# The opening of an audio tower kernel, reordered: constants on ScalarE's queue, samples ahead of the patch weights

## The chip, the cores and the metric

The kernel runs on one core of a Trainium2 chip. The metric is the device time of one execution in microseconds (us). TensorE is called PE below, VectorE DVE, ScalarE ACT, GpSimd POOL, and SyncE SP.

## What is computed

The reference takes x of 64 sequences x 256 samples x 128 features in float32 and does three things in a row. Cut to what matters:

```python
patches = x[:, idx, :]                       # 31 patches of 16 samples, stride 8
h = layernorm(einsum('bnk,dk->bnd', patches, W) + b) * gamma + beta      # d = 192

# a selective state space block on layernorm(h): norm, @ W_in (192 x 902), causal convolution of 4 taps,
# silu, recurrence over 31 steps with decay exp(dt * -exp(A_log)), gate, rms norm * rms_w, @ W_out (384 x 192)
h = h + block(layernorm(h), ...)

# three experts, each sequence sent to its best one by softmax(mean(x) @ Wg.T)
h = h + where(expert chosen, gelu(x @ W1 + b1) @ W2 + b2, 0) * score
```

## The kernel before, in words

The kernel has two stages. Stage one runs over eight groups g of eight sequences; a group has two tiles j of four sequences (124 rows). The loop is a software pipeline: body(g) embeds group g (`embed`), does the first half of the state space block for group g-1, the second half for g-2, and writes rows of g-3. Bodies 0 to 3 or so are unrolled, the middle ones are a hardware loop. Stage two runs the experts over 18 gathered tiles. Each engine has its own program, written out in order by hand; engines wait for one another on semaphores, and nothing reorders the work within an engine.

Weights and activations are held as a high part (float32r) and a low part, the rest. PE transposes the raw data into PSUM banks, ACT copies the high part out (`high`), DVE subtracts to get the low part (`low`). The patch weights `WT` are made so too: `wtraw` comes in two halves c (96 output columns each, 768 KB each); PE transposes half 0 and then half 1 into banks 0 to 7, ACT writes the high parts of two taps at a time, DVE the low parts.

The opening before, ahead of body 0:

- SP issues every transfer: both halves of `wtraw`, samples `xraw` of tiles 0 and 1 (512 KB each), `wiraw` (the raw W_in, 676.5 KB), then 17 transfers of constants that count on one semaphore `c_const`: five broadcasts to 124 rows (`tokb`, `gamma`, `beta`, `dtb`, `alog`), `woraw` (the raw W_out, 288 KB), and eleven small ones, of runs of 4 to 16 bytes (`lnw` to `WgT`). After that comes the load of tile 2's samples.
- PE transposes the weights as they land, then `turn_x(0, 0, 0)` and `turn_x(1, 1, 0)` transpose the samples of tiles 0 and 1 through banks 0 and 1. Body 0 follows: `embed(0, 0)`, `turn_x(2, 0, 1)`, `embed(1, 1)`, `turn_x(3, 1, 1)`. A `turn_x` may overwrite bank h only when DVE's `low` of the tile before has read it (`v_xl`).
- ACT does `WT`, `high(0, 0)`, the high part of W_in (`WIh`), `high(1, 1)`, `WDT`, and after `c_const` the exponential `expa`.
- DVE does `WT`, `low(0, 0)`, the low part of W_in (`WIl`), waits for all 17 constants, does `alogc`, three `WO` (W_out times rms_w), `rate`, and only then body 0, whose first piece is `low(1, 1)`.

Inside body 0 DVE does, in this order: `low(1, 1)`, `embedding(0, 0)` (bias added from PSUM, statistics), `low(2, 0)`, `norm_a(0, 0)`, `statistics_b(0, 0)`, `norm_b(0, 0)`, `embedding(0, 1)`, `norm_a(0, 1)`. POOL does the roots and the scaling in between (`root_a`, `scale`, `root_b`). In body 1 DVE goes on with `statistics_b(0, 1)` and `norm_b(0, 1)`, and PE needs both tiles' result for `turn_norms(0)`. There is one bank `bE` for all embeddings: `embed(k)` starts when DVE has read `embed(k - 1)` out.

Of the kernel before, what the change touches and what calls it, by code (L numbers as in the profile page):

```python
# [67 lines left out]
def audio_tower(nc, x, tok_W, tok_b, tok_gamma, tok_beta, ln_w, ln_b, W_in, conv_w, conv_b, dt_bias,  # L68
# [36 lines left out]
    with ctx:  # L105
# [98 lines left out]
        woraw = sb("woraw", [128, NC, DM], stack=raw)  # L204
# [65 lines left out]

        c_const = sem("c_const")
# [85 lines left out]
        CONSTS = 17  # L357
# [343 lines left out]
        def _(sp):  # L701
# [6 lines left out]

            for c in range(2):
                sp.dma_start(wtraw[:, c, :], tok_W[c * DH:(c + 1) * DH, :]).then_inc(c_wt[c], 16)  # L710
            load_x(0, 0)
            load_x(1, 1)
            sp.dma_start(wiraw[:, :, :], W_in.rearrange("(c p) k -> p c k", p=DH)).then_inc(c_wi, 16)
            for dst, src in ((tokb, tok_b), (gamma, tok_gamma), (beta, tok_beta), (dtb, dt_bias),
                             (alog, A_log)):
                sp.dma_start(dst[:, :], src.partition_broadcast(T)).then_inc(c_const, 16)  # L716
            sp.dma_start(woraw[:, :, :], W_out.rearrange("(c p) d -> p c d", p=128)).then_inc(c_const, 16)
            with nc.allow_non_contiguous_dma(reason="small constants by partition"):
                sp.dma_start(lnw[:, :], ln_w.rearrange("(c p) -> p c", p=DH)).then_inc(c_const, 16)
# [28 lines left out]
            def body(g):  # L748
# [28 lines left out]
        def _(pool):  # L777
# [24 lines left out]
            raw_weights_read(pool)  # L802

# [111 lines left out]
        def _(act):  # L915
            ac = nc.scalar

            for r in range(PL // 2):
                act.wait_ge(t_wt, r + 1)
                ac.activation(WT[:, 2 * r:2 * r + 2, 0:DM],  # L920
                              bank[r][:, 0:2 * DM].rearrange("p (t d) -> p t d", t=2),
                              ACT.Copy).then_inc(a_wt, 1)
# [5 lines left out]

            def add_skip(q, j):
# [5 lines left out]
            def body(g):  # L935
# [665 lines left out]
```

## Time and profile before

| | us |
|---|---|
| median of 3 executions | 416.71 (416.68 to 418.02) |
| profiled execution, first to last instruction | 415.6 |
| PE busy | 334.2 (80%) |
| DVE busy | 260.9 (63%) |
| POOL busy | 192.6 (46%) |
| ACT busy | 173.1 (42%) |

The profiled execution's own time beyond its span isn't listed; the median of the runs stands 1.1 us above the span, which is what lies around the first and the last instruction. PE is the busiest engine, but a share over 415.6 us says little of the first 40 us, where the change is: there the order of the waits counts. The page shows that stretch in its first four columns of 10.4 us.

### The profile page before, as it was taken

The page shows a single profiled execution, that of the slowest core. Times are in us where ns is not written, and L with a number is a line of the kernel's source. Part 1 is how long each engine was busy: PE and PEld are TensorE (multiplying, and loading weights), DVE is VectorE, ACT ScalarE, POOL GpSimd, SP SyncE. Part 2 cuts the span into 40 slices and gives each one's busy share as a digit, 9 for nine tenths or more (in the row PEclk, how much of TensorE's full clock was granted, in tenths as well). Part 3 has the DMA queues.
Part 4 walks back from the last instruction along what each step waited for, and adds up shares of the span by engine and source line. Part 5 has one row for each costly group of instructions (what it writes and reads, how often), then busy time and mean ns, then how long its engine had stood idle before and what let it go on. Part 6 is the DMA issues. An engine that isn't in the chain of part 4 may idle for free.

```text
span 415.6 us, 8178 instructions
## 1 busy us (share of the span) xinstructions
PE 334.2 (80%) x2236; PEld 313.9 (76%) x2237; DVE 260.9 (63%) x776; ACT 173.1 (42%) x373; POOL 192.6 (46%) x353
## 2 busy tenths in 40 slices
PE   3829879969979969969979979963308999899991
PEld 3829769959969959959969959953208988888981
DVE  0634678877977977977976877162514655566542
ACT  1611575644653653654553736210004444344430
POOL 2005354554654653663663481131055466666543
PEclk9968998978979979979969955556557999999998
DMA  8633050050050050040020000000011111111100
GB/s 227 150 103 101 3 164 3 6 160 1 25 159 5 24 158 4 21 158 4 20 58 7 20 4 24 0 9 11 18 46 29 30 38 35 34 31 30 26 16 22
DMA packets 16617, 20.62 MB, mean 50 GB/s; under 512 B 7047, under 2 KB 12821, under 8 KB 16397
## 3 DMA queue, kind: packets, MB, share of 16 engines
q1 hardware_dynamic: 12556, 17.15, 13.9%
q0 software_dynamic: 4032, 3.12, 3.2%
q8 instruction: 14, 0.23, 0.2%
q14 instruction: 15, 0.11, 0.1%
HBM read 16.83 MB, written 3.25 MB: 48 GB/s over the span
## 4 chain that ended last, share of the span: by engine, by line
PE 39%; DVE 17%; issue 14%; POOL 12%; DMA 9%; SPq 5%; ACT 2%; POOLq 1%; DVEq 1%; ACTq 0%
PE bank L1403 8%; DMA hid<-hrow 5%; DVE acc L1245 5%; PE bank L613 4%; PE bank L1401 3%; PE bank L1455 3%; PE bank L643 3%; PE bank L1473 3%; PE bank L1494 2%; POOL rows L426 2%; SPq L716 2%; DMA rows<-hid,idg 2%; PE bank L1480 2%; PE bank L1430 2%; POOL rs L833 2%
## 5 line engine op out<-in xcount | busy, mean ns | idle before, releaser
L1403 PE MATMUL bank<-WT,xTh 128*124 128x384 f32 x256 | 87.4, 396 | 0.1
L1401 PE MATMUL bank<-WT,xTl 128*124 128x192 f32 x240 | 65.4, 273 | 0.0
L1245 DVE SCALAR_TENSOR_TENSOR acc<-taps,cw,acc 128x240 f32<-128x240 f32 (+2 forms) x96 | 52.4, 545 | 5.9 <-ACT acc L980 5.9
L1403 PEld LDWEIGHTS bank<-WT,xTh 128*124 128x124 f32 x256 | 53.6, 209 | 0.3 <-issue 0.3
L1401 PEld LDWEIGHTS bank<-WT,xTl 128*124 128x124 f32 x240 | 50.8, 212 | 0.0
L643 PE MATMUL bank<-W2s,hTh 128*124 x108 | 34.2, 365 | 6.9 <-DVE hTl L577 6.7
L1455 PE MATMUL bank<-xnh,WIh 96*128 96x248 f32 x112 | 33.3, 298 | 0.0
L1455 PE MATMUL bank<-xnl,WIh 96*128 96x248 f32 x112 | 33.0, 295 | 0.0
L1455 PE MATMUL bank<-xnh,WIl 96*128 96x248 f32 x112 | 33.0, 295 | 0.0
L426 POOL DMA_INDIRECT rows<-hid,idg x18 | 25.8, 1432 | 12.3 <-issue 12.3
L437 POOL DMA_INDIRECT out<-res,ids x18 | 24.6, 1366 | 13.6 <-issue 13.6
L472 ACT ACTIVATE hTh<-bank 128x372 fp32r<-128x372 f32 x36 | 15.3, 478 | 33.7 <-PE bank L656 33.7
L613 PE MATMUL bank<-W1h,bTh 96*124 x72 | 28.0, 389 | 0.4 <-issue 0.4
L643 PEld LDWEIGHTS bank<-W2s,hTh 128*124 128x124 f32 x108 | 19.9, 185 | 10.4 <-issue 10.2
L1385 PE MATMUL bank<-ident,xraw 128*128 128x128 f32 x128 | 19.0, 295 | 9.1 <-DVE xTl L1065 9.1
L457 ACT ACTIVATE hg<-bank 124x384 f32<-124x384 f32 x36 | 17.7, 490 | 20.0 <-PE bank L613 20.0
L567 DVE TENSOR_SCALAR bb<-rows 124x192 f32<-124x192 f32 x18 | 8.5, 472 | 27.3 <-DMA rows<-hid,idg 27.2
L613 PE MATMUL bank<-W1h,bTl 96*124 x72 | 25.0, 347 | 0.0
L613 PE MATMUL bank<-W1l,bTh 96*124 x72 | 24.9, 346 | 0.0
L636 PE MATMUL bank<-W2s,hTl 128*124 x108 | 24.6, 255 | 0.0
L1385 PEld LDWEIGHTS bank<-ident,xraw 128*128 128x128 f32 x128 | 15.8, 155 | 10.8 <-DMA xraw<-in_x 7.9
L1455 PEld LDWEIGHTS bank<-xnl,WIh 96*128 96x128 f32 x112 | 23.2, 207 | 0.0
(194 smaller groups left out, 888.2 us busy)
## 6 DMA issues: line engine op xcount, KB each, us to landing
xraw<-in_x SPq DMA_DIRECT2D x16, 512.0 KB, 5.3
w1raw<-in_L_ffn_W SPq DMA_DIRECT2D x6, 288.0 KB
w2raw<-in_L_ffn_W SPq DMA_DIRECT2D x6, 288.0 KB, 3.5
wtraw<-in_L_tok_W SPq DMA_DIRECT2D x2, 768.0 KB, 7.0
hid<-hrow SPq DMA_DIRECT2D x16, 94.0 KB
wiraw<-in_L_attn_W_in SPq DMA_DIRECT2D x1, 676.5 KB, 11.4
CT<-BC SPq DMA_DIRECT2D x8, 62.0 KB, 4.0
woraw<-in_L_attn_W_out SPq DMA_DIRECT2D x1, 288.0 KB
```

The source lines that it names most:

```text
L426: gp.indirect_dma_start(out=rows[:, p, :], out_offset=None, in_=hid, in_offset=bass.IndirectOffsetOnAxis(ap=idg[:, p:p + 1], axis=0), boun ...
L437: gp.indirect_dma_start(out=out_rows, out_offset=bass.IndirectOffsetOnAxis(ap=ids[:, p:p + 1], axis=0), in_=res[:, p, :], in_offset=None, ...
L457: ac.activation(hg[:, par, f * FH:(f + 1) * FH], eU[f][0:T, 0:FH], ACT.Gelu)\
L472: ac.activation(hTh[:, p, f * HT:(f + 1) * HT], eH[f][:, 0:HT], ACT.Copy)\
L613: last = te.matmul(eU[f][0:T, 0:FH], a[0:k, par, c * T:(c + 1) * T], b[0:k, w], start=(n == 0), stop=(n == 5))
L636: te.matmul(eD[p][0:T, DM:2 * DM], hTl[:, p, c * T:(c + 1) * T], W2s[:, ds(e_down * FC + c, 1), 0:DM].rearrange("p a d -> p (a d)"), start ...
L643: last = te.matmul(eD[p][0:T, 0:2 * DM], hTh[:, p, c * T:(c + 1) * T], W2s[:, ds(e_down * FC + c, 1), :].rearrange("p a d -> p (a d)"), st ...
L1245: st.did(ve.scalar_tensor_tensor(a[:, :, back * SB:T], p[:, :, 0:T - back * SB], cw[:, i, TAPS - 1 - back:TAPS - back], a[:, :, back * SB: ...
L1385: last = te.transpose(bT[h][:, r * 128:(r + 1) * 128], xraw[:, j, (4 * h + r) * F:(4 * h + r + 1) * F], ident[:, :])
L1401: te.matmul(bE[0:T, DM:2 * DM], lo[:, t % ST, w], WT[:, t, 0:DM], start=False, stop=False, skip_group_check=True)
L1403: last = te.matmul(bE[0:T, 0:2 * DM], hi[:, t % ST, w], WT[:, t, :], start=(t == 0), stop=(t == PL - 1), skip_group_check=True)
L1455: last = te.matmul(bIn[i][:, 0:T2], w[:, c, col:col + 128], a[:, c, :], start=(n == 0), stop=(n == 5))
```

## The change

The 17 constant transfers move from SP's queue to ACT's, ahead of all of ACT's other work. The three that the embedding needs (`tokb`, `gamma`, `beta`) get a semaphore of their own, `c_tok`, for which DVE and POOL wait ahead of body 0; `c_const` counts the other 14. W_out now lands in `w2raw`, so SP's first `load_experts` waits for `WO`. On SP the samples of tile 0 go ahead of the patch weights.

PE turns the samples of tile 0 first. The patch weights follow, in banks `WBANK = (2, 0, 1, 3, 4, 5, 6, 7)`: pair r = 1 and r = 2 of the weights use the banks 0 and 1 in which the samples were turned, so they wait for DVE's `low(0, 0)`. `embed(0, 0)` waits tap by tap for the split of the weights and not for all of it, and `turn_x(1, 1, 0)` stands after its tap 9. ACT does `high(0, 0)` ahead of `WT`, DVE `low(0, 0)` ahead of `WT`. `WIh`, `WDT`, `expa` on ACT and `alogc`, `WIl`, `WO`, `rate` on DVE move into body 0.

```diff
@@ SP
+            load_x(0, 0)
             for c in range(2):
                 sp.dma_start(wtraw[:, c, :], tok_W[c * DH:(c + 1) * DH, :]).then_inc(c_wt[c], 16)
-            load_x(0, 0)
             load_x(1, 1)
             sp.dma_start(wiraw[:, :, :], W_in.rearrange("(c p) k -> p c k", p=DH)).then_inc(c_wi, 16)
-            for dst, src in ((tokb, tok_b), (gamma, tok_gamma), (beta, tok_beta), (dtb, dt_bias),
-                             (alog, A_log)):
...
                 if piece(g - 1):
+                    if isinstance(g, int) and g == 1:
+                        sp.wait_ge(v_wo, NC)
                     need(sp, p_w1, 2 * (g - 1))
                     load_experts(g - 1)
@@ ACT
+            for dst, src in ((tokb, tok_b), (gamma, tok_gamma), (beta, tok_beta)):
+                act.dma_start(dst[:, :], src.partition_broadcast(T)).then_inc(c_tok, 16)
+            for dst, src in ((dtb, dt_bias), (alog, A_log)):
+                act.dma_start(dst[:, :], src.partition_broadcast(T)).then_inc(c_const, 16)
+            act.dma_start(w2raw[:, :, :], W_out.rearrange("(c p) d -> p c d", p=128)).then_inc(c_const, 16)
...
+            high(0, 0)
+            for r in range(PL // 2):
+                act.wait_ge(t_wt, r + 1)
+                ac.activation(WT[:, 2 * r:2 * r + 2, 0:DM],
+                              bank[WBANK[r]][:, 0:2 * DM].rearrange("p (t d) -> p t d", t=2),
+                              ACT.Copy).then_inc(a_wt, 1)
...
                 if live(g + 1):
                     high(2 * g + 2, 0)
+                if isinstance(g, int) and g == 0:
+                    act.wait_ge(c_wi, 16)
+                    ac.activation(WIh[:, :, :], wiraw[:, :, :], ACT.Copy).then_inc(a_wi, 1)
...
                 if live(g):
                     add_skip(g, 0)
+                if isinstance(g, int) and g == 0:
+                    ac.activation(WDT[:, :, :], wiraw[:, :, WI - H:WI], ACT.Copy).then_inc(a_wi, 1)
+                    act.wait_ge(c_const, 16 * CONSTS)
+                    act.wait_ge(v_alog, 1)
+                    ac.activation(expa[:, :], alogc[:, :], ACT.Exp).then_inc(a_expa, 1)
@@ DVE
                 if live(g):
                     norm_a(g, 0)
+                if isinstance(g, int) and g == 0:
+                    dve.wait_ge(c_const, 16 * CONSTS)
+                    ve.tensor_scalar(alogc[:, :], alog[:, :], LOG_MAX, None, ALU.min).then_inc(v_alog, 1)
...
+                if isinstance(g, int) and g == 0:
+                    dve.wait_ge(a_wi, 1)
+                    ve.tensor_tensor(WIl[:, :, :], wiraw[:, :, :], WIh[:, :, :].bitcast(F32), ALU.subtract)\
+                      .then_inc(v_wi, 1)
                 if live(g):
                     norm_a(g, 1)
...
+                if isinstance(g, int) and g == 0:
+                    for c in range(NC):
+                        ve.tensor_scalar(WO[:, c, :], w2raw[:, c, :], rmsw[:, c:c + 1], None, ALU.mult)\
+                          .then_inc(v_wo, 1)
+                    dve.wait_ge(a_expa, 1)
+                    ve.tensor_scalar(rate[:, :], expa[:, :], 1.0 / RATE_UNIT, None, ALU.mult)\
+                      .then_inc(v_wo, 1)
@@ PE
+            turn_x(0, 0, 0)
+            for c in range(2):
+                pe.wait_ge(c_wt[c], 16)
+                for r in range(PL // 2):
+                    if c == 0 and WBANK[r] < 2:
+                        pe.wait_ge(v_xl, WBANK[r] + 1)
...
             def embed(k, j, taps=(0, PL)):
-                if isinstance(k, int) and k == 0:
-                    pe.wait_ge(v_wt, PL // 2)
...
                 for t in range(*taps):
+                    if isinstance(k, int) and k == 0 and t % 2 == 0:
+                        pe.wait_ge(v_wt, t // 2 + 1)
...
+                if isinstance(g, int) and g == 0:
+                    embed(0, 0, (0, 10))
+                    turn_x(1, 1, 0)
+                    embed(0, 0, (10, PL))
```

## Rows read from the trace of the kernel before

**Rows 1.** The page: busy shares and granted TensorE clock in 40 slices

```profile
PE   3829879969979969969979979963308999899991
PEclk9968998978979979979969955556557999999998
DMA  8633050050050050040020000000011111111100
```

**Rows 2.** Waits of 12 to 30 us: who waited for whom, total, times, longest

```profile
PE bank L1385 <- DVE xTl L1065: 9.1, 2, 7.7
DVE alogc L1353 <- DMA WgT<-in_L_ffn_Wg: 8.3, 1, 8.3
```

**Rows 3.** SP's queue in order of time: start us, duration us, transfer

```profile
3.91 0.40 SPq L716 DMA_DIRECT2D tokb<-in_L_tok_b  x1
4.69 4.50 SPq L716 DMA_DIRECT2D beta<-in_L_tok_beta  x1
9.23 1.49 SPq L716 DMA_DIRECT2D dtb<-in_L_attn_dt_bias  x1
10.77 3.08 SPq L716 DMA_DIRECT2D alog<-in_L_attn_A_log  x1
13.88 1.15 SPq L717 DMA_DIRECT2D woraw<-in_L_attn_W_out  x1
15.08 0.81 SPq L719 DMA_DIRECT2D lnw<-in_L_attn_ln_w  x1
15.93 0.47 SPq L720 DMA_DIRECT2D lnb<-in_L_attn_ln_b  x1
20.94 0.47 SPq L735 DMA_DIRECT2D WgT<-in_L_ffn_Wg  x1
```

**Rows 4.** Chain of work that ended last, 0 to 90 us: start us, duration us, what

```profile
20.94 5.85 DMA WgT<-in_L_ffn_Wg
```

**Rows 5.** Timeline of all engines: start us, duration us, instruction, count, idle before

```profile
0.83 1.28 ACT L920 ACT_TABLE_LOAD   x1 [0.83 <-PEq L1587]
9.63 2.83 PE L1374 MATMUL bank<-ident,wtraw 96*128 96x96 f32 x16 [0.22 <-DMA wtraw<-in_L_tok_W]
10.88 3.81 DVE L1058 TENSOR_TENSOR WT<-bank,WT 128x384 fp32r<-128x384 f32 x8 [7.85 <-ACT WT L920]
12.25 1.81 PE L1385 MATMUL bank<-ident,xraw 128*128 128x128 f32 x8
13.35 0.60 ACT L927 ACTIVATE xTh<-bank 128x512 fp32r<-128x512 f32 x1
14.61 1.27 DVE L1065 TENSOR_TENSOR xTl<-bank,xTh 128x512 fp32r<-128x512 f32 x2
15.43 1.16 PE L1385 MATMUL bank<-ident,xraw 128*128 128x128 f32 x8 [1.37 <-DVE xTl L1065]
16.35 0.42 PE L1403 MATMUL bank<-WT,xTh 128*124 128x384 f32 x1
16.46 2.03 DVE L1350 TENSOR_TENSOR WIl<-wiraw,WIh 96x1804 fp32r<-96x1804 f32 x1 [0.58 <-ACT WIh L1027]
20.77 0.36 PE L1403 MATMUL bank<-WT,xTh 128*124 128x384 f32 x1
```

**Rows 6.** Windows: busy us of PE, PEld, DVE, ACT, POOL, clock, DMA share, GB/s

```profile
4.00:8.00 4.00, 1.38 (x9) 1.42 (x10) 0.00 (x0) 0.00 (x0) 0.00 (x0) 1.00 0.99 257
9.50:11.00 1.50, 1.37 (x9) 1.37 (x10) 0.12 (x1) 0.74 (x2) 0.00 (x0) 1.00 1.04 415
11.00:13.00 2.00, 2.00 (x14) 2.00 (x13) 2.00 (x5) 2.00 (x7) 0.00 (x0) 1.00 1.06 290
28.80:34.20 5.40, 5.38 (x22) 5.40 (x23) 3.75 (x11) 1.19 (x2) 1.96 (x4) 0.50 0.31 99
```

**Rows 7.** DMA answer, 13 to 16 us: busy tenths in 40 slices, packets, bytes

```profile
DMA  5899568783537232322233222222322222289499
...
DMA packets 388, 0.38 MB, mean 126 GB/s; under 512 B 24, under 2 KB 353, under 8 KB 388
```

**Rows 8.** Timeline of DVE and PE, 36 to 44 us

```profile
36.80 1.03 PE L1385 MATMUL bank<-ident,xraw 128*128 128x128 f32 x8
38.26 0.16 DVE L1092 BATCH_NORM_AGGREGATE mv<-st 124x2 f32<-124x6 f32 x1
39.35 0.38 DVE L1099 TENSOR_SCALAR h<-emb,mv,rs 124x192 f32<-124x192 f32 x1 [0.93 <-POOL rs L809]
41.13 0.36 DVE L1109 BATCH_NORM_STATS2 st<-h 124x6 f32<-124x192 f32 x1 [1.39 <-POOL h L818]
43.65 0.60 PE L1419 MATMUL bank<-ident,xc 124*96 124x124 f32 x4 [0.98 <-DVE xc L1121]
```

More of the change, by code:

```diff
@@ L916, in _ @@
             ac = nc.scalar
[L918 to L922, printed above, removed]
+            for dst, src in ((tokb, tok_b), (gamma, tok_gamma), (beta, tok_beta)):
[3 more added lines that the diff above has]
+            act.dma_start(w2raw[:, :, :], W_out.rearrange("(c p) d -> p c d", p=128)).then_inc(c_const, 16)
+            with nc.allow_non_contiguous_dma(reason="small constants by partition"):
+                act.dma_start(lnw[:, :], ln_w.rearrange("(c p) -> p c", p=DH)).then_inc(c_const, 16)
+                act.dma_start(lnb[:, :], ln_b.rearrange("(c p) -> p c", p=DH)).then_inc(c_const, 16)
+                act.dma_start(cw[:, 0, :], conv_w[DI:DI + 128, :]).then_inc(c_const, 16)
+                act.dma_start(cw[:, 1:CH, :], conv_w[0:DI, :].rearrange("(c p) k -> p c k", p=128))\
+                   .then_inc(c_const, 16)
+                act.dma_start(cb[:, 0:1], conv_b[DI:DI + 128].rearrange("(p a) -> p a", a=1))\
+                   .then_inc(c_const, 16)
+                act.dma_start(cb[:, 1:CH], conv_b[0:DI].rearrange("(c p) -> p c", p=128))\
+                   .then_inc(c_const, 16)
+                act.dma_start(rmsw[:, :], rms_w.rearrange("(c p) -> p c", p=128)).then_inc(c_const, 16)
+                for half in range(2):
+                    act.dma_start(Dc[half * HD:(half + 1) * HD, :],
+                                  D.rearrange("(c a) -> a c", a=2)[half, :].partition_broadcast(HD))\
+                       .then_inc(c_const, 16)
+                for c in range(2):
+                    act.dma_start(WgT[:, c, :], Wg[:, c * DH:(c + 1) * DH].rearrange("e p -> p e"))\
+                       .then_inc(c_const, 16)
             def high(k, j):
@@ L1021, in body @@
                     add_skip(g, 0)
+                if isinstance(g, int) and g == 0:
[3 more added lines that the diff above has]
+                    ac.activation(expa[:, :], alogc[:, :], ACT.Exp).then_inc(a_expa, 1)
                 if live(g + 1):
                     high(2 * g + 3, 1)
-            high(0, 0)
-            act.wait_ge(c_wi, 16)
-            ac.activation(WIh[:, :, :], wiraw[:, :, :], ACT.Copy).then_inc(a_wi, 1)
+                if isinstance(g, int) and g == 0:
+                    act.wait_ge(v_wi, 1)
             high(1, 1)
-            ac.activation(WDT[:, :, :], wiraw[:, :, WI - H:WI], ACT.Copy).then_inc(a_wi, 1)
-            act.wait_ge(c_const, 16 * CONSTS)
-            act.wait_ge(v_alog, 1)
-            ac.activation(expa[:, :], alogc[:, :], ACT.Exp).then_inc(a_expa, 1)
-            raw_weights_read(act)
             bodies(act, body, 3, NG - 1, NG + 1)
@@ L1054, in _ @@
             dve.wait_ge(p_mask, 9)
-            for r in range(PL // 2):
-                dve.wait_ge(a_wt, r + 1)
-                ve.tensor_tensor(WT[:, 2 * r:2 * r + 2, DM:2 * DM],
-                                 bank[r][:, 0:2 * DM].rearrange("p (t d) -> p t d", t=2),
-                                 WT[:, 2 * r:2 * r + 2, 0:DM].bitcast(F32), ALU.subtract).then_inc(v_wt, 1)
             def low(k, j):
@@ L1567, in body @@
                     turn_x(2 * g + 3, 1, g + 1)
-            turn_x(0, 0, 0)
-            turn_x(1, 1, 0)
             bodies(pe, body, 4, NG - 1, NG + 2)
```

68 lines of the change are left out of this document (22 added, 46 removed).

## The prediction, made before the result was known

> **What bounds the kernel now.** I read the page's 40 slices first. PE is busy 6 to 9 tenths in the slices of stage one but only 3, 8, 2 in the first three, the granted clock dips in the third and fourth, and the DMA engines are busiest in the first two [rows 1]. So the opening, and not the steady pipeline, is what this change can touch, and a shift there is carried to the end: from body 1 on the same chain runs with the same lengths.
>
> The waits come second. Between 12 and 30 us PE stands still 7.7 us for DVE's `xTl` (`low(1, 1)`), and DVE stands still 8.3 us for the last constant, WgT [rows 2]. The third view is SP's queue [rows 3]. SP issues up to its seventh transfer in a few tenths of a microsecond each. The eighth (beta) takes 4.50 us, and the next four 1.49, 3.08, 1.15 and 0.81. After that an issue is cheap again, but there are ten left, 15.93 to 21.41, so 0.55 us each with gaps. The last one lands 5.85 us after its issue began, at 26.8 [rows 4]. So before: the first embedding runs 16.35 to 21.13, PE waits until 28.8, and its clock is then at half (0.50, the 1.2 GHz level, against 2.4) for 28.80 to 34.20, 5.4 us of work in which 22 matmuls ran [rows 6]. `embed(1, 1)` ends at about 36.9, where `turn_x(3, 1, 1)` starts at 36.80 [rows 8]. Call that end E; before it is 37.0.
>
> **What goes away.** DVE no longer waits for the constants ahead of `low(1, 1)`, so the 7.7 us hole and the slow clock behind it vanish. The whole question is when the first embedding can start now, and that hangs on A, the time at which ACT is through with its 17 issues and can do `high(0, 0)`.
>
> **The new chain from A**, in durations of [rows 5]. `xTh` 0.60 and the first half of `xTl` 0.68 (1.27 for two): at A + 1.3 bank 0 is free, at A + 2.0 bank 1. PE's pair r = 0 is done long before, pair 1 fits between, and six pairs of half 0 are left: 12 transposes x 0.177 (2.83 for 16) = 2.1, to A + 4.1. Half 1: 2.8, to A + 6.9. DVE's last `WT` ends 14.69 - 9.63 = 5.1 after half 1 begins, A + 9.2, and the first ten taps take 16ths of 4.8 us (16.35 to 21.13), 3.0, to A + 9.9: each tap's weights are ready, so the tap by tap wait costs nothing. `turn_x(1, 1, 0)` inside it 1.2, the last six taps 1.8: the first embedding ends at A + 12.9. `turn_x(2, 0, 1)` 1.1, `embed(1, 1)` 4.8: A + 18.8. For a clock that is still low in the first stretch after the idle time I add 0.6 (the low stretch [rows 6] was 5.4 us long; here nearly all of that falls on the transposes, whose 0.177 is already a slow price: eight sample transposes right behind them took 1.81, eight at 15.43 only 1.16 [rows 5]). So E = A + 19.4, if the second half of `wtraw` has landed by A + 4.1, else it counts from that landing.
>
> **What is added behind E.** DVE gets `WIl`, 2.03 us [rows 5], between `embedding(0, 1)`, which ends 1.4 after E (38.26 + 0.16 [rows 8]), and `norm_a(0, 1)`. Before, DVE idled 0.93 there for POOL's root [rows 8], so 2.03 - 0.93 = 1.1 is new, and it is on the path: `norm_a` 39.35, POOL's scaling and root, `xc`, and PE waits 0.98 for it at 43.65 [rows 8]. If that wait's slack were cut it would be less, but PE has nothing else to do there: 1.1. `WO` and `rate` (0.9 us) stand where DVE idles for POOL's scaling (1.39 before `statistics_b` [rows 8]): 0; without that cover 0.9. `alogc` waits for the 14 constants after `norm_a(0, 0)`, about A + 16; the last lands 5.85 after its issue, which is within that: 0. SP's new wait for `WO` stands in body 1, behind the store of CT and ahead of the experts' loads, which ACT first reads in body 2: 0. `WIh` (1.7) and `WDT` on ACT fall after `high(2, 0)`, and nothing but `WIl` waits for them: 0.
>
> Sum: new E plus 1.1 against 37.0, so the change is worth A + 19.4 + 1.1 - 37.0 = **A - 16.5**. ACT free at 16.5 us is the point that decides.
>
> **How large is A?** Lower bound: no issue stalls. Ten small issues 5.5 and seven others at 0.40 (tokb's row) 2.8 from 0.84, 9.1; and the table load 1.28 [rows 5], which stood ahead of ACT's first activation and may now stand behind the issues: 10.4. Upper bound: SP's own time for the same 17, 3.91 to 21.41 = 17.5 us, from 0.84, plus the load: 19.6; and, since the sample load of tile 2 (512 KB, 1.3 us at the 415 GB/s of [rows 6]) now comes among them, about 21.
>
> Which is it nearer to? SP's stalls ended at 9.19, 10.72, 13.85, 15.03 and 15.89, thus with the ends of transfers ahead, not by their own size: beta is no larger than gamma. A queue takes some seven transfers of these shapes (or some number of rows), and the next issue waits for old ones to move. ACT's queue starts without the large loads ahead of it, which speaks for the lower bound. But its transfers move on the same engines, which SP's 3.3 MB keep full, 0.99 and 1.06, until about 13.4 [rows 6, 7]. The broadcasts are badly placed: when they moved, alone, 353 packets under 2 KB took 3 us [rows 7], with two to three tenths of the 16 engines busy, so some 4 of them: 124 rows on 4 engines are 31 packets of 768 B on each for one broadcast. SP has 40 packets in all on an engine (12 of the 192 weight rows of 8 KB, 16 of the 256 sample rows, 12 of the 192 rows of `wiraw`). If packets of the two queues alternate, tokb is through when 31 of SP's are, about 11 us, and gamma not before SP's are through, 13.4. From the eighth issue on ACT is then where SP was: at about 13.4 two or three stalled issues are over and ten remain. 13.4 + 5.5 = 18.9, with the table load 20.2. I take **A = 20**, near the upper bound: 20 - 16.5 = +3.5.
>
> The Trainium skill says ("DMA: Bandwidth & Descriptors", "Issuing engines are not separate DMA queues") that transfers started by different engines end up on the same 16 DMA engines and interleave, so that a second issuing engine saves only issue time; by that rule the constants cannot get ahead of SP's loads for nothing, and the sum would be the +3.5 above. Its section "Queues, rings and completion order" says a DMA engine alternates between queues by whole packets of several descriptors; by that the broadcasts would pass in longer runs and tokb by about 4 us, but the issues after it would still wait for later ones. No row of this trace has two such queues at once, so neither is shown.
>
> **The forecast**: profiled span 415.6 + 3.5 = 419.1; the runs stand 1.1 above the span, so 420.2 us. With A from 17.5 to 22 that likeliest case runs from 417.7 to 422.5.
>
> **Rivals.**
>
> 1. *ACT's issues hardly stall* (the other side). The new queue has its own room and the small packets slip between the large ones. A = 10.4: -6.1, 410.6 us. For it: no large transfer stands ahead in that queue; the broadcasts alone need only 3 us. Against it: the stalls of the same transfers on SP, and the full engines. It decides from A under 16.5, so if the last stall ends before about 9.7 us. If issues on ACT are even cheaper, the landing of the second half of `wtraw` (9.6 before, some 2 us later now with tile 0's samples and the broadcasts ahead, 11.6) takes over: 11.6 instead of A + 4.1, A = 7.5, -9: 407.7.
> 2. *Partly stalled*, A 12 to 16: two or three stalls, over when tokb and gamma are. -0.5 to -4.5, some 414 us.
> 3. *No change*: A within 1.2 us of 16.5, or a slip that body 1's waits take in. 416.7.
> 4. *Slower by more*, A over 22 or `alogc` late: if the last constant lands after A + 16, DVE's `embedding(0, 1)` waits, and PE after it. 423 and more.
>
> **How the numbers follow.** Chances: likeliest case 0.46, rival 1 0.28, rival 2 0.13, rival 3 0.07, rival 4 0.06. About 0.3% (1.25 us) is what a measurement of this kernel tells from no change. Faster 0.28 + 0.12 = 0.40; the same 0.09; slower 0.46 + 0.06, less the edge, 0.51. The two large cases lie on both sides, so the range must span both: 409 to 422.5 leaves out the cheapest form of rival 1 and most of rival 4. The likeliest one's own range is 417.7 to 422.5.
>
> **What would show it.** In ACT's queue after: an issue of some microseconds at about the eighth, and the last issue ending near 19. `xTh` starting near 20. PE idle after the pair r = 0 until about 21, with only 32 transposes then until 27; first embedding ending near 33; no hole of 7 us behind it; `embed(1, 1)` ending near 39.4 with matmuls at the full clock; DVE idle before `norm_a(0, 1)` gone and `WIl` in its place. What would make me wrong: ACT's issues all under 0.7 us, then `xTh` starts near 10 and the first embedding ends near 23. The chain behind A and the 1.1 us of `WIl` can be read apart from A in either case.

## The result and the profile after

| | before | after |
|---|---|---|
| median of 4 executions, us | 416.69 | 431.06 (430.21 to 432.49) |
| profiled execution, first to last instruction | 415.6 | 429.7 |

The ratio is 1.0349, with a 95% interval from 1.0314 to 1.0384: the change made the kernel 3.5% slower. I had forecast 420.2 and a range of 409 to 422.5. The sign was that of the likeliest case, the time was outside the range.

The page of the changed kernel, its slices (10.7 us each) and its new queue, against [rows 1]:

```profile
PE   1029878996997997988979988976216999999992
PEclk9999959897897996996996975556555999999998
DMA  7921202204005014013020000000011111111100
...
q10 hardware_dynamic: 3968, 0.60, 1.0%
```

PE now does almost nothing for three slices (1, 0, 2) where it did 3, 8, 2. The constants have a queue of their own, q10: 3968 packets for 0.6 MB.

ACT's queue and first work now are the counterpart of SP's queue before [rows 3]. Columns: start, duration, what was issued or done, and in brackets the idle time before it.

```profile
1.75 0.47 ACTq L897 DMA_DIRECT2D beta<-in_L_tok_beta  x1
2.25 1.15 ACTq L899 DMA_DIRECT2D dtb<-in_L_attn_dt_bias  x1
3.43 1.91 ACTq L899 DMA_DIRECT2D alog<-in_L_attn_A_log  x1
5.37 1.66 ACTq L900 DMA_DIRECT2D w2raw<-in_L_attn_W_out  x1
7.06 13.47 ACTq L902 DMA_DIRECT2D lnw<-in_L_attn_ln_w  x1
20.56 0.47 ACTq L903 DMA_DIRECT2D lnb<-in_L_attn_ln_b  x1
...
26.01 1.13 ACTq L919 DMA_DIRECT2D WgT<-in_L_ffn_Wg  x2
27.17 1.28 ACT L926 ACT_TABLE_LOAD   x1 [27.17 <-issue]
28.46 1.08 ACT L926 ACTIVATE xTh<-bank 128x512 fp32r<-128x512 f32 x2
```

One issue, the seventh, holds ACT for 13.47 us. It moves 768 bytes. ACT's last issue ends at 27.14, the table load follows, and `high(0, 0)` starts at 28.46. PE, by tile:

```profile
8.66 1.94 PE L1391 MATMUL bank<-ident,xraw 128*128 128x128 f32 x8 [8.66 <-DMA xraw<-in_x]
13.93 0.59 PE L1403 MATMUL bank<-ident,wtraw 96*128 96x96 f32 x2 [3.33 <-DMA wtraw<-in_L_tok_W]
29.93 5.20 PE L1403 MATMUL bank<-ident,wtraw 96*128 96x96 f32 x30 [15.41 <-DVE xTl L1068]
...
46.11 1.03 PE L1391 MATMUL bank<-ident,xraw 128*128 128x128 f32 x8
55.81 1.03 PE L1438 MATMUL bank<-ident,xc 124*96 124x124 f32 x4 [2.97 <-DVE xc L1130]
56.64 1.91 PE L1391 MATMUL bank<-ident,xraw 128*128 128x128 f32 x8
```

After the pair r = 0 PE waits 15.41 us, by the releaser for DVE's `xTl`, which itself waits for ACT's `xTh`: the wait's root is the queue of ACT. `turn_x(3, 1, 1)` starts at 46.11 (before 36.80 [rows 8]), `turn_norms(0)` at 55.81 (before 43.65 [rows 8]).

Between these two, DVE. The first row is of the kernel before, the rest are of the changed one:

```profile
37.00 0.36 DVE L1085 TENSOR_TENSOR emb<-bank,tokb 124x192 f32<-124x192 f32 x1 [0.84 <-PE bank L1403]
...
46.89 0.38 DVE L1130 TENSOR_SCALAR xc<-h,mv,rs 124x192 f32<-124x192 f32 x1 [1.37 <-POOL rs L811]
47.19 0.35 DVE L1094 TENSOR_TENSOR emb<-bank,tokb 124x192 f32<-124x192 f32 x1
...
48.53 1.99 DVE L1359 TENSOR_TENSOR WIl<-wiraw,WIh 96x1804 fp32r<-96x1804 f32 x1
51.23 0.38 DVE L1108 TENSOR_SCALAR h<-emb,mv,rs 124x192 f32<-124x192 f32 x1 [0.71 <-POOL rs L787]
...
53.29 0.36 DVE L1118 BATCH_NORM_STATS2 st<-h 124x6 f32<-124x192 f32 x1 [0.17 <-DVE rate L1368]
```

`embedding(0, 1)` (the rows `emb`) started 0.20 us after `turn_x(3, 1, 1)` before and starts 1.08 after it now: DVE has first to finish `norm_b(0, 0)` (`xc`), which waits for POOL's root. Then comes `WIl`, and POOL's next root beside it:

```profile
48.68 1.90 POOL L786 TENSOR_TENSOR rs<-mv,eps 124x1 f32<-124x1 f32 x1 [1.09 <-DVE mv L1101]
```

The windows of the changed kernel (bounds, length, busy time of PE, PE's weight loads, DVE, ACT and POOL, the granted clock, the DMA share, GB/s):

```profile
4.00:8.00 4.00, 0.00 (x0) 0.00 (x0) 0.00 (x0) 0.00 (x0) 0.00 (x0) 1.00 0.96 223
14.00:20.50 6.50, 0.52 (x2) 0.23 (x2) 0.00 (x0) 0.00 (x0) 0.00 (x0) 1.00 0.94 209
52.80:55.80 3.00, 0.04 (x1) 0.02 (x1) 1.44 (x6) 0.00 (x0) 1.77 (x7) 0.92 0.00 0
55.80:58.80 3.00, 2.80 (x13) 2.43 (x13) 2.46 (x8) 1.83 (x4) 0.64 (x3) 0.50 0.01 3
```

The DMA engines are about as busy as in [rows 6], but move 209 to 223 GB/s where they moved 257 to 415, and stay so until 20.5 where that ended at about 13.4 before. And a second thing had no counterpart at this place before: PE idles for 3 us at 52.8 to 55.8, and the clock is at 0.50 (1.2 GHz) from there, which stretches the first half of the state space block. ACT's first `taps`, which reads PE's first product with W_in, shows the price. It stood 5.40 us behind `turn_norms(0)` before (first row) and stands 8.33 behind it now (second row):

```profile
49.05 0.38 ACT L978 ACTIVATE taps<-bank 128x248 f32<-128x248 f32 x1 [1.27 <-PE bank L1455]
64.14 0.38 ACT L986 ACTIVATE taps<-bank 128x248 f32<-128x248 f32 x1 [2.91 <-PE bank L1474]
```

So the shift grows down the chain: 9.3 us at `turn_x(3, 1, 1)`, 12.2 at `turn_norms(0)`, 15.1 at `taps`; 1.0 comes back in the pipeline behind it, and 14.1 is left at the end of the span.

### The profile page after: what moved, and what is told of

Its sections match the earlier page's. It is cut to its first block, busy times and chain, and to the rows that moved or that the text cites. A ratio compares the mean times of both kernels' runs of the same rounds, so it can differ in the third digit from the quotient of the medians.

```text
span 429.7 us, 8175 instructions
## 1 busy us (share of the span) xinstructions
PE 335.3 (78%) x2236; PEld 314.5 (73%) x2237; DVE 261.5 (61%) x776; ACT 172.7 (40%) x373; POOL 193.9 (45%) x353
## 3 DMA queue, kind: packets, MB, share of 16 engines
q1 hardware_dynamic: 8588, 16.55, 13.4%
q10 hardware_dynamic: 3968, 0.60, 1.0%
## 4 chain that ended last, share of the span: by engine, by line
PE 39%; DVE 16%; issue 14%; POOL 13%; DMA 7%; ACTq 6%; ACT 2%; POOLq 1%; DVEq 1%; SPq 0%
PE bank L1422 8%; DMA hid<-hrow 5%; PE bank L1474 5%; DVE acc L1254 4%; PE bank L1420 3%; PE bank L614 3%; ACTq L902 3%; POOL rows L427 3%; PE bank L1492 3%; PE bank L1513 2%; PE bank L644 2%; DMA rows<-hid,idg 2%; PE bank L1449 2%; PE bank L1499 2%; POOL out L438 2%
## 5 line engine op out<-in xcount | busy, mean ns | idle before, releaser
L1422 PE MATMUL bank<-WT,xTh 128*124 128x384 f32 x256 | 85.6, 389 | 1.0 <-DVE emb L1096 0.9
L1422 PEld LDWEIGHTS bank<-WT,xTh 128*124 128x124 f32 x256 | 52.4, 205 | 1.4 <-issue 1.4
L1420 PEld LDWEIGHTS bank<-WT,xTl 128*124 128x124 f32 x240 | 49.5, 206 | 0.0
L1068 DVE TENSOR_TENSOR xTl<-bank,xTh 128x512 fp32r<-128x512 f32 x32 | 20.4, 679 | 27.9 <-ACT xTh L926 27.9
L427 POOL DMA_INDIRECT rows<-hid,idg x18 | 25.8, 1432 | 12.2 <-issue 12.2
L786 POOL TENSOR_TENSOR rs<-mv,eps 124x1 f32<-124x1 f32 x16 | 4.9, 309 | 52.3 <-DVE mv L1101 52.3
```

The source lines that it names most:

```text
L427: gp.indirect_dma_start(out=rows[:, p, :], out_offset=None, in_=hid, in_offset=bass.IndirectOffsetOnAxis(ap=idg[:, p:p + 1], axis=0), boun ...
L1068: ve.tensor_tensor(xTl[:, j, h * 512:(h + 1) * 512], bT[h][:, :], xTh[:, j, h * 512:(h + 1) * 512].bitcast(F32), ALU.subtract)\
L1420: te.matmul(bE[0:T, DM:2 * DM], lo[:, t % ST, w], WT[:, t, 0:DM], start=False, stop=False, skip_group_check=True)
L1422: last = te.matmul(bE[0:T, 0:2 * DM], hi[:, t % ST, w], WT[:, t, :], start=(t == 0), stop=(t == PL - 1), skip_group_check=True)
```

## The experiments

The theory I took to the chip was that ACT's engine time is what is lost: nothing ACT computes can start before its last issue, and issues stall. The rivals: that the moved splits in body 0 or PE's new order cost the time; and, for the length of the stalls, a limit of the queue itself (so many transfers or rows outstanding) against sharing of the DMA engines with SP's loads. Time with no other note: median of the runs, ratio against the kernel before on the same chip, 95% interval.

**1. Constants back on SP's queue**, behind `wiraw`; the rest of the change is kept.

```diff
@@ ACT
-            for dst, src in ((tokb, tok_b), (gamma, tok_gamma), (beta, tok_beta)):
-                act.dma_start(dst[:, :], src.partition_broadcast(T)).then_inc(c_tok, 16)
...
@@ SP
             sp.dma_start(wiraw[:, :, :], W_in.rearrange("(c p) k -> p c k", p=DH)).then_inc(c_wi, 16)
+            for dst, src in ((tokb, tok_b), (gamma, tok_gamma), (beta, tok_beta)):
+                sp.dma_start(dst[:, :], src.partition_broadcast(T)).then_inc(c_tok, 16)
...
```

> The changed kernel with one part undone: the 17 constant transfers stand on SP's queue again, behind the raw W_in; all the rest of the change is kept. Theory Q (the loss comes from ScalarE standing in its own 17 issues until 27.15 us): xTh starts at about 9 instead of 28.46 us, the second half of the patch weights lands by 11 to 12, the first embedding ends near 20, the next one waits for tile 2's samples (issued at 21.45 before, landed near 28) and ends near 35, then the split of W_in costs its 3 us: 416 to 421 us, so 10 to 15 less than the changed kernel. Rival (the new order on TensorE, ScalarE and VectorE is itself slow, whoever issues): 427 to 431 us.

420.96 us, 1.0102 [1.0061, 1.0144], span 418.5. `xTh` starts at 6.10 and all 32 weight transposes are over at 13.95. So the queue on ACT carries 11.2 of the 14.1 us of span (by the medians, of two chips, 10.1 of 14.4). But the hole only moves: SP's issues stall as before, and PE waits for tile 2's samples, which are issued behind them. SP's and PE's lines:

```profile
4.86 4.33 SPq L713 DMA_DIRECT2D beta<-in_L_tok_beta  x1
```

```profile
29.36 1.97 PE L1390 MATMUL bank<-ident,xraw 128*128 128x128 f32 x8 [8.59 <-DMA xraw<-in_x]
```

`turn_x(3, 1, 1)` is at 36.94, where it was before (36.80 [rows 8]): the early first embedding bought nothing, because samples, not constants, were the next thing late. The 2.9 us still lost come behind it: `turn_norms(0)` is at 45.78 (+2.1), and the clock is at 0.50 and 0.55 in the six us from 48.7.

**2. The queue alone**: the kernel before, with only the 17 constants at the head of ACT's queue.

```diff
@@ ACT
+            for dst, src in ((tokb, tok_b), (gamma, tok_gamma), (beta, tok_beta), (dtb, dt_bias),
+                             (alog, A_log)):
+                act.dma_start(dst[:, :], src.partition_broadcast(T)).then_inc(c_const, 16)
...
             for r in range(PL // 2):
                 act.wait_ge(t_wt, r + 1)
```

> The kernel before with one part of the change alone: the same 17 constant transfers at the head of ScalarE's queue, SP keeps its own five loads in the old order. Theory Q: ScalarE's last issue ends near 26 us, its first WT copy starts near 28 instead of 10.26, the first embedding ends near 39 instead of 21.1, the hole behind it (7.7 us) is gone, so the second embedding ends 8 to 9 us later than before: 424 to 427 us. Rival (the stalls came from the samples ahead of the weights): ScalarE's issues over by 20 us, and 416 to 419 us.

424.11 us, 1.0171 [1.011, 1.0231], span 423.6. This kernel has nothing of the change but the queue and is 8.0 us of span slower. ACT's view:

```profile
3.69 5.63 ACTq L898 DMA_DIRECT2D woraw<-in_L_attn_W_out  x1
9.34 9.15 ACTq L900 DMA_DIRECT2D lnw<-in_L_attn_ln_w  x1
...
25.65 3.17 ACT L920 ACTIVATE WT<-bank 128x384 fp32r<-128x384 f32 x8
```

DVE's `embedding(0, 1)`:

```profile
45.09 0.35 DVE L1085 TENSOR_TENSOR emb<-bank,tokb 124x192 f32<-124x192 f32 x1
```

The same transfer stalls; `WT` starts at 25.65 and not 10.26. `turn_x(3, 1, 1)` is at 44.02 (+7.2). `embedding(0, 1)` starts 1.07 us after it, as in the changed kernel, and `turn_norms(0)` comes at 51.73 (+8.1), though nothing of W_in's split or of `WO` stands in between here. So 0.9 us of the loss is a first tile whose norm DVE and POOL finish after PE has ended the second embedding. `taps` at 57.13 is 5.4 behind `turn_norms(0)`, at the full clock.

**3. The five broadcasts to 128 rows** instead of 124, in the changed kernel (four more rows land that nothing reads).

```diff
-        tokb = sb("tokb", [T, DM])
+        tokb_all = sb("tokb", [128, DM]);  tokb = tokb_all[0:T, :]
...
-                act.dma_start(dst[:, :], src.partition_broadcast(T)).then_inc(c_tok, 16)
+                act.dma_start(dst[:, :], src.partition_broadcast(128)).then_inc(c_tok, 16)
```

> The changed kernel with the five broadcast transfers (tokb, gamma, beta, dtb, alog) made to 128 rows instead of 124; all else is kept, the four more rows are read by nobody. Theory H (the seventh issue stalls 13.47 us because each broadcast moved on about 4 of the 16 engines, where its packets alternate with SP's large ones): with 128 rows the packets spread over all engines, the stalls on ScalarE's queue shrink from 18 us to under 6, the last issue ends near 15, and the time is 418 to 422 us. Rival (the stall goes by the number of transfers or by SP's large loads as a whole, however the rows are spread): the last issue stays above 24 us and the time within 2 us of 431.

426.8 us, 1.0219 [1.0163, 1.0275], span 426.3. It lies between the two expectations. ACT's issues:

```profile
4.67 0.74 ACTq L907 DMA_DIRECT2D lnw<-in_L_attn_ln_w  x1
...
6.58 5.01 ACTq L911 DMA_DIRECT2D cw<-in_L_attn_conv_w  x1
11.62 4.90 ACTq L913 DMA_DIRECT2D cb<-in_L_attn_conv_b  x1
...
17.62 3.44 ACTq L920 DMA_DIRECT2D Dc<-in_L_attn_D  x2
```

The stall at the seventh is gone and three others, 13.4 us in all, stand further back. `high(0, 0)` starts 4.9 us earlier than in the changed kernel, at 23.55. The last issue ends at 22.22 and not 27.14. That is 4.9 of the 16.3 us that the stalls cost (experiment 9), so the 124 rows account for about a third of the stall and are not its whole cause. The Trainium skill ("DMA: Bandwidth & Descriptors", "Why a DMA increments its semaphore by 16 and not by 1") gives the number of DMA engines that a transfer runs on as the largest number up to 16 that divides the slowest dimension of both its sides, so 4 for 124 rows and 16 for 128. The direction agrees with the 4.9 us here; on which engines the packets ran is not shown.

**4. W_in's split ahead of body 0** in the changed kernel: `WIh`, `WDT` on ACT and `WIl` on DVE go behind `WT`.

```diff
@@ ACT, behind WT
+            act.wait_ge(c_wi, 16)
+            ac.activation(WIh[:, :, :], wiraw[:, :, :], ACT.Copy).then_inc(a_wi, 1)
+            ac.activation(WDT[:, :, :], wiraw[:, :, WI - H:WI], ACT.Copy).then_inc(a_wi, 1)
@@ DVE, behind WT
+            dve.wait_ge(a_wi, 1)
+            ve.tensor_tensor(WIl[:, :, :], wiraw[:, :, :], WIh[:, :, :].bitcast(F32), ALU.subtract)
...
@@ ACT and DVE, body 0: the same lines removed
```

> The changed kernel with the split of W_in (WIh and WDT on ScalarE, WIl on VectorE) ahead of body 0, right behind the split of the patch weights, instead of in body 0. Theory W (WIl between embedding(0,1) and norm_a(0,1) costs 2.9 us, for VectorE's 2.0 and for GpSimd's first root, which took 1.91 instead of 0.19 us beside it; the wait then lets TensorE's clock fall for another 2 to 3 us): about 426 us, and the sample transposes of body 1 at 1.16 us for 8 and not 1.91. Rival (that stretch has slack that is taken up in body 1): 430 to 431 us.

427.34 us, 1.0265 [1.0197, 1.0333], span 425.2. `turn_x(3, 1, 1)` is unchanged (46.09), `turn_norms(0)` 1.7 us earlier than in the changed kernel at 54.10, `taps` 3.1 earlier at 61.00. PE, then POOL, then the windows:

```profile
54.10 0.60 PE L1436 MATMUL bank<-ident,xc 124*96 124x124 f32 x4 [1.28 <-DVE xc L1132]
```

```profile
48.65 0.19 POOL L786 TENSOR_TENSOR rs<-mv,eps 124x1 f32<-124x1 f32 x1 [1.09 <-DVE mv L1103]
```

```profile
54.00:57.00 3.00, 2.17 (x16) 1.66 (x17) 2.90 (x8) 2.17 (x5) 0.64 (x2) 1.00 0.01 3
57.00:60.00 3.00, 3.00 (x17) 3.00 (x17) 1.80 (x5) 1.26 (x4) 1.33 (x3) 0.61 0.01 3
```

POOL's root takes 0.19 us again, not 1.90, PE waits 1.28 and not 2.97, and the clock falls later and for less long. So the place of `WIl` cost 1.7 us on the chain, and 1.4 more came with the clock. The Trainium skill ("SBUF — State Buffer", "SBUF: two separate sides") says that a DVE instruction with two inputs in SBUF and a GpSimd instruction that reads SBUF take one pair of ports as an exclusive lock, the second waiting out the whole instruction of the first; the traces agree, as the root beside the 1.99 us `WIl` took 1.90 and without it 0.19.

**5. The same 17 transfers on ACT's queue, behind `WT`** in ACT's order; nothing else differs from the changed kernel.

```diff
@@ ACT
-            for dst, src in ((tokb, tok_b), (gamma, tok_gamma), (beta, tok_beta)):
-                act.dma_start(dst[:, :], src.partition_broadcast(T)).then_inc(c_tok, 16)
...
             high(0, 0)
             for r in range(PL // 2):
...
+            for dst, src in ((tokb, tok_b), (gamma, tok_gamma), (beta, tok_beta)):
+                act.dma_start(dst[:, :], src.partition_broadcast(T)).then_inc(c_tok, 16)
...
```

> The changed kernel with the same 17 transfers on the same ScalarE queue, but issued behind the high parts of the first samples and of the patch weights instead of ahead of them. Theory Q (what costs is only that ScalarE's work stands behind its issues): the first xTh starts near 6 as with the constants on SP, the WT copies near 11 to 12, the 17 issues take some 9 us from 15 to 24 with no stall over 2 us, the first samples' embedding ends near 20, low(1,1) comes near 26, the last constant lands near 30 and holds VectorE a little, the second embedding ends near 33, and with the 4 us that the split of W_in costs in body 0 the time is 415 to 419 us against 431. Rival (ScalarE's queue itself is slow for such transfers): issues still stall for 10 us and more, 424 us and up.

416.3 us, 1.0003 [0.9974, 1.0032], span 416.4: no difference from before. All of the loss is gone, with the constants still on ACT:

```profile
5.91 0.60 ACT L900 ACTIVATE xTh<-bank 128x512 fp32r<-128x512 f32 x1 [3.79 <-PE bank L1391]
...
18.20 1.05 ACTq L914 DMA_DIRECT2D lnw<-in_L_attn_ln_w  x1
```

No single issue takes over 1.08 us here. Twelve of the 17 start at 17.09 or later; of SP's loads, W_in had landed at 16.3, and tile 2's samples landed at 17.4. The 17 still keep ACT for 10.3 us (14.67 to 24.99), so `high(1, 1)` waits for them until 25.04, and PE waits 4.87 ahead of `turn_x(2, 0, 1)`. PE's gap ahead of `turn_norms(0)` and the clock at half behind it are there too (3.01 us, `taps` 7.9 behind).

**6. Experiments 1 and 4 together**: both diffs, nothing more.

> The constants on SP's queue again (as in sp_consts) and the split of W_in ahead of body 0 (as in wi_early), both together. If the two costs add, it stands 3.7 us under sp_consts: about 417 us, the same as the kernel before within 1 us. Rival (they overlap, since both feed the same wait for tile 2's samples): 419 to 421 us.

417.7 us, 1.0035 [1.0005, 1.0065], span 415.3. `turn_norms(0)` at 44.05 and `taps` 5.4 behind it at 49.49, the clock at 1.00. The two terms add up. What is left is small: 0.4 us at `turn_norms(0)` and `taps`, and 1.5 us between the medians (417.7 against 416.2 on that chip), where the interval just leaves out no change. Nor does the new order bring anything, as the third wait (tile 2's samples, 7.59 us on PE) is still there.

**7. That wait taken away too**: tile 2's load goes ahead of the 14 later constants on SP, and what waits for those (`alogc`, `expa`) stands at the end of body 0.

```diff
@@ SP
                 sp.dma_start(dst[:, :], src.partition_broadcast(T)).then_inc(c_tok, 16)
+            load_x(2, 0)
             for dst, src in ((dtb, dt_bias), (alog, A_log)):
@@ DVE, body 0
-                if isinstance(g, int) and g == 0:
-                    dve.wait_ge(c_const, 16 * CONSTS)
-                    ve.tensor_scalar(alogc[:, :], alog[:, :], LOG_MAX, None, ALU.min).then_inc(v_alog, 1)
...
                 if isinstance(g, int) and g == 0:
+                    dve.wait_ge(c_const, 16 * CONSTS)
+                    ve.tensor_scalar(alogc[:, :], alog[:, :], LOG_MAX, None, ALU.min).then_inc(v_alog, 1)
                     for c in range(NC):
```

> sp_wi_early with two more moves: SP loads tile 2's samples ahead of the 14 later constants instead of behind them, and VectorE's wait for these constants (with alogc, and ScalarE's expa) stands at the end of body 0. Theory X (what holds the reordered opening at 417 to 421 us is TensorE's 8.6 us wait for tile 2's samples, which land at 29 because they are queued behind the constants): tile 2's samples are there when the first embedding ends near 20.5, the second embedding ends near 27 instead of 36.9, the constants land near 29 and cost VectorE 1 to 2 us, and the time is 406 to 410 us. Rival (another wait takes its place, the constants or tile 3's samples, issued behind them): the second embedding ends early but turn_norms(0) still comes near 43, 414 to 417 us.

410.83 us, 0.9854 [0.9799, 0.9909], span 410.2: 6.9 us under experiment 6 on the same chip, for the two moves together, and a little above the 406 to 410 expected. `turn_x(2, 0, 1)` is at 20.35, and the hole moves on to tile 3's samples:

```profile
30.20 1.97 PE L1387 MATMUL bank<-ident,xraw 128*128 128x128 f32 x8 [4.26 <-DMA xraw<-in_x]
```

**8. Experiment 7 with 128-row broadcasts**, the edit of experiment 3 on SP's queue.

```diff
-                sp.dma_start(dst[:, :], src.partition_broadcast(T)).then_inc(c_tok, 16)
+                sp.dma_start(dst[:, :], src.partition_broadcast(128)).then_inc(c_tok, 16)
```

> sp_x2_first with the five broadcasts made to 128 rows, as in bcast128. If the stalls of SP's issues (4.33, 2.13, 3.41 us) go by the packets that pile up on a few DMA engines, they shrink, the last constant lands 2 to 4 us sooner and tile 3's samples too; where these are what VectorE and TensorE wait for in sp_x2_first, the time falls by 1 to 3 us. If they are not waited for: the same as sp_x2_first within 0.7 us.

409.33 us, 0.9791 [0.9711, 0.9871], span 407.5. The issue of beta in experiment 7 (first row), then SP's issues and PE here:

```profile
4.89 4.26 SPq L713 DMA_DIRECT2D beta<-in_L_tok_beta  x1
```

```profile
5.07 0.43 SPq L718 DMA_DIRECT2D beta<-in_L_tok_beta  x1
...
9.10 1.94 SPq L724 DMA_DIRECT2D lnw<-in_L_attn_ln_w  x1
```

```profile
26.45 1.09 PE L1392 MATMUL bank<-ident,xraw 128*128 128x128 f32 x8 [0.19 <-DMA xraw<-in_x]
```

The issue of beta, 4.50 us before [rows 3] and 4.26 in experiment 7, takes 0.43, and the last issue ends at 19.95 and not 24.91. The stalls are not all gone: issues of 1.94, 1.53 and 1.66 us stand further back. The prediction had left open whether such a queue fills by transfers or by rows; four rows more in each broadcast put the first stall off, so it is not the number of transfers alone. PE's wait for tile 3's samples falls from 4.26 to 0.19 us and `turn_norms(0)` comes 4.2 us earlier (34.20 against 38.42), but only 1.5 us of that is in the medians, and the two intervals overlap.

**9. The constants with no load beside them**: the changed kernel, but SP waits for all of `c_const` ahead of its first load. All of SP's loads come late in it; the question is ACT's queue.

```diff
@@ SP
+            sp.wait_ge(c_const, 16 * CONSTS)
             load_x(0, 0)
```

> The changed kernel, but SP starts its first load only when the 14 later constants have landed, so that ScalarE's 17 transfers move alone. It is meant for one look at the issues, its total time has no use (some 15 us above the changed kernel's stretch before TensorE can start). Theory S (the stalls come from sharing the DMA engines with SP's 3.3 MB): all 17 issues are through by 10 to 12 us, none longer than 2 us, against 27.15. Rival (the queue holds only so many packets, however fast they move): the seventh issue still stalls for 5 us or more and the last ends after 16 us.

```profile
4.18 1.05 ACTq L903 DMA_DIRECT2D lnw<-in_L_attn_ln_w  x1
...
9.70 1.13 ACTq L920 DMA_DIRECT2D WgT<-in_L_ffn_Wg  x2
10.86 1.28 ACT L927 ACT_TABLE_LOAD   x1 [10.86 <-issue]
```

No issue takes over 1.06 us, the last ends at 10.83, and all of `c_const` has landed by 14.54, when SP starts. The same queue in the same order thus loses 16.3 us to SP's transfers beside it. Whether the queue can hold only so much, and is emptied too slowly beside those loads, or the issue itself is slowed stays open. Its one execution took 424.7 us (span 423.1; the kernel before took 417.29 on that chip): even with every large load held back 13.7 us it was 6.4 us faster than the changed kernel, one execution against a median.

**10. Experiment 8, with `WO` ahead of `norm_b(0, 0)`, `expa` ahead of `add_skip(0, 0)` and `rate` at the end of body 0**, to keep PE's gap ahead of `turn_norms(0)` short.

```diff
@@ DVE, body 0
+                if isinstance(g, int) and g == 0:
+                    dve.wait_ge(c_const, 16 * CONSTS)
+                    ve.tensor_scalar(alogc[:, :], alog[:, :], LOG_MAX, None, ALU.min).then_inc(v_alog, 1)
+                    for c in range(NC):
+                        ve.tensor_scalar(WO[:, c, :], w2raw[:, c, :], rmsw[:, c:c + 1], None, ALU.mult)\
+                          .then_inc(v_wo, 1)
                 if live(g):
                     norm_b(g, 0)
```

> sp_x2_b128 with alogc and the three WO moved ahead of norm_b(0,0), where VectorE waits 1.37 us for GpSimd, expa ahead of add_skip(0,0), and rate at the end of body 0. In sp_x2_b128 turn_norms(0) comes at 34.2 behind 2 us of idle TensorE, and its clock is at half from about 37 to 42. If VectorE's chain gets 0.4 us shorter: turn_norms at 33.8, and 0.4 us less in all; if that is enough to keep the clock up, 2 to 3 us less, about 406. Rival (the constants have not landed by 25.5, so VectorE waits there and embedding(0,1) comes late): the same or up to 1 us more.

ACT's lines, and those that DVE loses further down, are left out. 408.47 us, 0.9792 [0.975, 0.9834]. In the profile `turn_norms(0)` comes at 34.70 and not 34.20, but the clock stays up where experiment 8 had it at 0.50. The window of experiment 8, then of this one:

```profile
37.20:40.20 3.00, 3.00 (x14) 3.00 (x14) 1.71 (x5) 1.17 (x4) 0.78 (x3) 0.50 0.00 0
```

```profile
37.20:40.20 3.00, 3.00 (x25) 3.00 (x26) 2.21 (x5) 1.71 (x6) 1.39 (x3) 1.00 0.00 0
```

25 matmuls against 14 in the same 3 us, and `taps` at 40.15 against 41.91, and yet the medians are the same. The profile alone does not show that the edit kept the clock up. It is of an execution with a mean granted clock of 0.859 and a span of 405.2 us. Two of this kernel's six executions had a mean clock of 0.859 or more, and so had three of the ten of experiment 8's kernel (spans 402.5 to 405.4), whose two profiled executions had 0.851. How much of the difference is the edit and how much the execution stays open.

**11. Experiment 8 once more, on the chip of experiment 10.** 

> sp_x2_b128 unchanged, for more rounds beside x2_b128_wo and the kernel before: 0.979 of the kernel before again, within 0.004.

408.05 us, 0.976 [0.9721, 0.98]. This version beats both kernels: the one before by 2.4%, and the changed one by 5.3% if medians of two chips are set side by side (408.05 / 431.06).

## Why the prediction was wrong

**The step that failed is "How large is A?".** I took 20, called 21 the upper end, and A was 28.45: 8.45 us, most of the miss of 10.6 us in the span (429.7 against 419.1). The upper end was wrong in kind. I used SP's own time for the 17 issues as the most that they could take, but SP's queue had its large loads in front of the constants and no other queue beside it. Now the two queues shared the engines. A count of the packets from 1 to 21 us in the changed kernel, by queue (packets, MB, share of the engines):

```profile
q1 hardware_dynamic: 811, 3.66, 76.5%
q10 hardware_dynamic: 678, 0.50, 11.9%
```

ACT's queue got 678 packets through while SP's got 811, each some six times as large (4.5 KB against 0.74). I had reckoned with such sharing, packet for packet, and still put the end of the stalls at 13.4, the end of the full engines before. But sharing slows both sides: tile 1's samples landed at 20.5, W_in at 22.8 and tile 2's samples at 23.8, the engines stayed full until 20.5, and the stall ended there (lnw, 20.53). 20.53 + ten issues (6.6) + table load 1.28 = 28.4. Of the 8.45, 7.1 is that end and 1.1 the ten issues, put at 5.5. Taking the end of the full engines from the undisturbed trace was the error. By the Trainium skill ("DMA: Bandwidth & Descriptors", "Issuing engines are not separate DMA queues") the two queues interleave on the same engines, which these rows agree with; that a second issuing engine saves issue time, which the section calls usually small, has its other side here, as that engine paid 26 us for it. Packet for packet did not hold at the start: ACT's queue had moved 121 packets by 5 us, about as many as tokb has rows, where I had tokb at 11 us; SP's had moved 106. From 12 to 19 us the two moved 348 and 350. The estimate of about 4 us for tokb that the prediction drew from the Trainium skill ("DMA: Bandwidth & Descriptors", "Queues, rings and completion order") is thus nearer; in what runs the packets went no row here shows. Experiment 9 shows the cause (no stall without those loads), experiment 5 the same from the other side, experiment 3 that the placement of the rows is about a third of it.

**The chain behind A held, and was 1.7 us shorter.** I had A + 19.4 for E, it was A + 17.7 (46.11). The first embedding ended at A + 12.0 (12.9 predicted): its taps started at 34.91, A + 6.5 and not 6.9, and took 5.5 us with `turn_x(1, 1, 0)` and not 6.0. Most of the rest is the 0.6 for a low clock, which was not needed there. The pair r = 0 was done at 14.5, PE waited for nothing but `low(0, 0)`, tap by tap waits cost nothing, and half 1 had landed long before.

**What is added behind E: 1.1 predicted, 2.9 measured** (12.2 at `turn_norms(0)` less 9.3). Three terms make it up. `WIl` cost 1.7 and not 1.1: the step counted DVE's own time and left out that POOL's root, which runs in just that stretch, could be held by it, so its 0.19 us became 1.90. Experiment 4 gives these 1.7 back. `WO` and `rate`, costed at 0, cost 0.3: `statistics_b(0, 1)` waited 0.17 for `rate` and came 2.06 us behind `h` where it came 1.78 behind it before. And 0.9 was no term at all: I had `embedding(0, 1)` end 1.4 us after E as before, but with the hole gone PE ends the second embedding 5.7 us after the first (40.41 to 46.11), and the norm of tile 0 on DVE and POOL takes 6.6 (40.61 to 47.19). Experiment 2 has that 0.9 without the other two; experiments 1 and 5 have the other two without it (+2.0); experiment 6 has the 0.3 alone. `alogc`, the experts' wait and `WIh` at 0 stand: `alogc` ran at 43.42 without a wait.

**The slow clock of body 1 was no term at all: +2.9.** I had PE's full clock behind the first stretch. DVE's lateness widened PE's gap ahead of `turn_norms(0)` from 0.98 to 2.97 us, and 8.33 us and not 5.40 passed until `taps`. Experiments 1 and 5, with gaps of 2.98 and 3.01, show the same fall; 2 and 6, with 1.01 and 1.28, do not have it. That gap alone does not decide it, as experiment 4 has the 1.28 of experiment 6 and its clock still falls, to 0.61 from 57 to 60 us. 1.0 us came back after `taps`; where, I did not trace.

The sum, from the predicted 419.1: 8.45 - 1.7 + 1.8 + 2.9 - 1.0 and 0.2 for E before (36.80 and not 37.0) make 10.65, where 10.6 was measured. Two slips of the prediction are smaller: an execution stands 1.6 us above its own span (431.31 against 429.7) and not 1.1, and A = 22 gives 422.2 by its own sum and not 422.5.

**The rivals.** Rival 4 ("A over 22", 423 and more, chance 0.06) is what happened, and by its first condition. Rival 1 rested on ACT's queue having its own room, and beside SP's loads it did not behave so. Its A of 10.4 was too low in any case: with nothing beside them the 17 issues and the table load end at 12.14 (experiment 9), which by the prediction's own sum is -4.4 and not -6.1. No run has a small A with the issues ahead and SP's loads beside them, so the sum itself is not tested there; experiment 5 is another order, in which the issues hold up `high(1, 1)`. That the 7.7 us hole would go was right: in the changed kernel `turn_x(2, 0, 1)` follows the first embedding at 40.41 without a wait, as the samples had long landed. Where the first embedding ends near 20 us it does not go but moves to the next late thing: tile 2's samples in experiments 1 and 6, `high(1, 1)` in 5, tile 3's samples in 7.

## What to carry to other kernels

An engine that issues transfers does not compute while an issue waits, so its time for the issues belongs on the chain. Here its length was set more by what moved on the DMA engines then than by the size of what it issued; put copies that others wait for first and constants behind them. When two queues share the engines, work out both ends anew: the end of the full engines in the old trace is no bound for either. And before constants change queues, look at which load they hold back where they are: here it was tile 2's samples. Moving that load ahead of the later constants on the same queue, with DVE's wait for these moved back, brought 6.9 us (417.7 to 410.83), where the rest of the reordering had brought none by itself. That load moved alone, in the kernel before, was not run.

## What the runs showed of the hardware

- The issue of a transfer of 768 bytes held its engine for 13.47 us beside another queue's large loads, and 1.05 us with nothing beside it. SP's own issues grew as well: SP's first two weight issues took 1.71 us where they took 1.03 in experiment 1, its second sample issue 1.78 against 0.57.
- The first samples landed 7.8 us after their issue in the changed kernel and 4.1 in experiments 1 and 9, where nothing of ACT's moved beside them.
- One POOL instruction on 124 x 1 values took 1.90 us beside a DVE subtraction of 96 x 1804 and 0.19 without it.
- The clock row reads 9 tenths or more in the slices of the first 32 us, yet eight sample transposes there took 1.94 us, about what they took at 56.64, in a window at 0.50 (1.91), and not the 1.03 of 46.11. In experiments 1 and 5 the eight that open PE's work took 1.94 too. So where PE has hardly run, a high clock in that row does not mean that work goes at the full rate, and the durations have to be read.
